# Rows scattered to expert regions per sequence, tiles loaded by register address, finished rows scattered to the output

### Which function is being tuned?

```python
k, pre = x @ Wz.T + bz, x @ Wh.T + bh
h[t] = sigmoid(-k[t]) * h[t-1] + sigmoid(k[t]) * g(pre[t])      # h[-1] = 0.5; g(v) = v + 0.5 if v >= 0 else sigmoid(v)
x = layernorm(x + h)
gates = softmax((x @ w_red) @ normalised(wg).T)                  # 8 experts
e, score = argmax(gates), max(gates)
o = gelu(x @ W1[e] + b1[e]) @ W2[e] + b2[e]
out = layernorm(x + score * o)
```

### What was edited?

The two groups go; tokens are routed sequence by sequence. Each expert has a region of 33 tiles in one DRAM buffer. Per sequence, TensorE makes 136 columns for each token in one matmul (the row without its mean, and the 8 gaps), ScalarE copies them and sums their squares, VectorE chooses the expert and adds the running count, and GpSimd scatters the raw rows (138 words: row, gaps, sum of squares, token number) into the regions. After sequence 4 a first list names 12 full tiles, and after sequence 7 a second one names the others, 36 tiles in all with a conditional rest of 3. SyncE loads each tile's rows and its expert's W1 by register address from the lists. Both normalisations are done in slot order; the second uses centred W2 and b2, so that no mean is needed, and an inverse square root by integer start and two steps on VectorE. b2 comes in through a bfloat16 matmul of three parts. GpSimd scatters the finished rows from slot order to the output; padding rows carry a token number out of bounds. Below are the parts that replace the table, the gathers and the two normalisations; the removed lines are those of the kernel above (`table`, `lanes`, `route_slots`, `gather_tokens`, `gather_outputs`, `add_b2`, `combine`, the stores of x and of the expert outputs).

```diff
+TG = TB + 1
+REGION = NT + 1
+PAD_TILE = E * REGION
+SLOT_ROWS = (PAD_TILE + 1) * P
+S1 = 4
+N1 = 12
+assert N1 * P <= (S1 + 1) * S - E * (P - 1) + P - 1
+SG = (N + E * (P - 1)) // P
+MAIN = NT + E // 2
+REST = SG - MAIN
+N2 = SG - N1
+Q = MAIN // 2
+QUADS = MAIN // 4
+assert MAIN % 4 == 0 and N1 % 4 == 0
+GAP, SSQ, ID = C, C + E, C + E + 1
+W = C + E + 2
+NO_ROW = 1 << 20
...
+            sp.wait_ge(pad_ready, 2)
+            sp.dma_start(slots_dram[PAD_TILE * P:(PAD_TILE + 1) * P, :], pad[:, :]).then_inc(padded, 16)
+            def load_rows(rows, i):
+                sp.dma_start(xg[:, i, :], slots_dram[bass.ds(rows * P, P), :]).then_inc(xg_done[batch_of(i)], 16)
+            def load_w1(e, i):
+                if i >= W1_RING:
+                    sp.wait_ge(up_done, (i - W1_RING) // 2 + 1)
+                sp.dma_start(w1x[:, i % W1_RING, :].rearrange("c (o h) -> c o h", o=1),
+                             w1_d[bass.ds(e, 1), :, :].rearrange("o c h -> c o h")).then_inc(w1_done[(i // 2) % (W1_RING // 2)], 16)
+            def load_tiles(a):
+                rows = numbers(ENG.SP, trow[0:1, a:a + 4], PAD_TILE)
+                e = numbers(ENG.SP, texp[0:1, a:a + 4], E - 1)
+                for i in range(4):
+                    load_rows(rows[i], a + i)
+                for i in range(4):
+                    load_w1(e[i], a + i)
+            sp.wait_ge(list_done[0], 1)
+            sp.wait_ge(scat_done[0], 16 * TB * (S1 + 1))
+            for a in range(0, N1, 4):
+                load_tiles(a)
+            sp.wait_ge(list_done[1], 1)
+            ends = numbers(ENG.SP, prow[0:1, :], PAD_TILE * P - P)
+            for e in range(E):
+                sp.dma_start(slots_dram[bass.ds(ends[e], P), :], pad[:, :]).then_inc(padded, 16)
+            sp.wait_ge(scat_done[1], 16 * TB * (B - 1 - S1))
+            sp.wait_ge(padded, 16 * (E + 1))
+            for a in range(N1, MAIN, 4):
+                load_tiles(a)
+            with sp.If(used_tiles(ENG.SP) > MAIN):
+                rows = numbers(ENG.SP, trow[0:1, MAIN:SG], PAD_TILE)
+                e = numbers(ENG.SP, texp[0:1, MAIN:SG], E - 1)
+                for i in range(REST):
+                    sp.dma_start(xg[:, MAIN + i, :], slots_dram[bass.ds(rows[i] * P, P), :]).then_inc(r_x, 16)
+                    sp.dma_start(r_w1[:, i, :].rearrange("c (o h) -> c o h", o=1),
+                                 w1_d[bass.ds(e[i], 1), :, :].rearrange("o c h -> c o h")).then_inc(r_w, 16)
+                sp.wait_ge(r_stored, 16 * REST)
+            sp.wait_ge(out_stored, 16 * MAIN)
...
+            def to_rows(s):
+                pe.wait_ge(s_done, s + 1)
+                if s == 0:
+                    pe.wait_ge(to_row_ready, 2)
+                else:
+                    pe.wait_ge(copied, s)
                 for j in range(TB):
+                    last = nc.tensor.matmul(row_tile(j), sT[:, s % RING, j * P:(j + 1) * P], to_row[:, :], start=True, stop=True)
+                last.then_inc(row_done, 1)
...
+            def rank(s):
+                pe.wait_ge(incl_done, s + 1)
                 if s == 0:
+                    pe.wait_ge(count_w_ready, 1)
+                out = route_ps[:, RANK:RANK + E * TB].rearrange("p (e t) -> p e t", e=E)
+                nc.tensor.matmul(out, before, oh[:, :, 1:TG], start=True, stop=False)
+                nc.tensor.matmul(out, ones, incl[:, :, 1:TG], start=False, stop=True).then_inc(rank_done, 1)
+            def count():
+                nc.tensor.matmul(route_ps[:, COUNT:COUNT + E], ones, incl[:, :, TB], start=True, stop=True).then_inc(counted, 1)
...
+            def down_tile(o, hid, e):
+                for k in range(K):
+                    nc.tensor.matmul(o, hid[:, k, :], w2f[:, bass.ds(e * H + k * C, C)], start=(k == 0), stop=False)
+                return nc.tensor.matmul(o, cb[0:3, CB_ONES:CB_ONES + P], b2p[:, bass.ds(e * C, C)], start=False, stop=True)
...
+            gates(1)
+            for s in range(B):
+                to_rows(s)
+                if s + 2 < B:
+                    gates(s + 2)
+                rank(s)
+                if s in (S1, B - 1):
+                    count()
...
+            def keep_rows(s):
+                act.wait_ge(row_done, s + 1)
+                nc.scalar.copy(pay[:, tiles(s), 0:C + E].rearrange("p (a b) c -> p a b c", a=2), row_all).then_inc(copied, 1)
+                act.wait_ge(copied, s + 1)
+                if s:
+                    act.wait_ge(squared, s)
+                for j in range(TB):
+                    last = nc.scalar.activation(junk[:, j, :], pay[:, s * TB + j, 0:C], ACT.Square,
+                                                accum_out=pay[:, s * TB + j, SSQ:SSQ + 1])
+                last.then_inc(squared, 1)
...
+            def squares(q):
+                act.wait_ge(q_done, q + 1)
+                if q >= 2:
+                    act.wait_ge(sq_done, q - 1)
+                for j in range(2):
+                    i = 2 * q + j
+                    last = nc.scalar.activation(junk2[:, i % 4, :], qy[:, i, :], ACT.Square, accum_out=ssq2[:, i:i + 1])
+                last.then_inc(sq_done, 1)
...
+            sigmoids(0)
             for s in range(B):
+                if s + 1 < B:
+                    sigmoids(s + 1)
+                keep_rows(s)
+                if s >= 1:
+                    for n in range((s - 1) * W2_PART, min(s * W2_PART, E * K)):
+                        centre_w2(n)
...
+            def scatter_rows(s):
+                pool.wait_ge(slot_done, s + 1)
+                pool.wait_ge(copied, s + 1)
+                pool.wait_ge(squared, s + 1)
+                if s == 0:
+                    pool.wait_ge(ids_ready, 1)
+                for t in range(s * TB, (s + 1) * TB):
+                    nc.gpsimd.indirect_dma_start(out=slots_dram, out_offset=bass.IndirectOffsetOnAxis(ap=slot[:, t:t + 1], axis=0),
+                                                 in_=pay[:, t, :], in_offset=None).then_inc(scat_done[stage(s)], 16)
+            def store_tile(i, stored):
+                nc.gpsimd.indirect_dma_start(out=out_d, out_offset=bass.IndirectOffsetOnAxis(ap=xg_id[:, i, :], axis=0),
+                                             in_=qy[:, i, :], in_offset=None, bounds_check=N - 1, oob_is_err=False).then_inc(stored, 16)
+            for s in range(B):
+                scatter_rows(s)
+            for i in range(MAIN):
+                if i % 4 == 0:
+                    pool.wait_ge(y_done, i // 4 + 1)
+                store_tile(i, out_stored)
...
+            ROUTE = 5
+            def choose(s):
+                c = ROUTE * s
+                gap = pay[:, tiles(s), GAP:GAP + E]
+                dve.wait_ge(copied, s + 1)
+                nc.vector.reduce_max(mx[:, :], gap, AX.X).then_inc(rc, 1)
+                dve.wait_ge(rc, c + 1)
+                nc.vector.tensor_tensor(gap, gap, over(mx[:, :], E), ALU.subtract).then_inc(gap_done, 1)
+                dve.wait_ge(gap_done, s + 1)
+                nc.vector.scalar_tensor_tensor(out=key[:, :, :], in0=gap, scalar=0.0,
+                                               in1=cf[:, CF_DESC:CF_DESC + TB * E].rearrange("p (t e) -> p t e", e=E),
+                                               op0=ALU.is_equal, op1=ALU.mult).then_inc(rc, 1)
+                dve.wait_ge(rc, c + 2)
                 nc.vector.reduce_max(kmx[:, :], key[:, :, :], AX.X).then_inc(rc, 1)
+                dve.wait_ge(rc, c + 3)
+                nc.vector.tensor_tensor(oh[:, :, 1:TG].rearrange("p e t -> p t e"), key[:, :, :], over(kmx[:, :], E),
                                         ALU.is_equal).then_inc(rc, 1)
+                dve.wait_ge(rc, c + 4)
+                if s == 0:
+                    dve.wait_ge(oh_base, 1)
                 nc.vector.tensor_tensor_scan(incl[:, :, :].rearrange("p e t -> p (e t)"), cf[:, CF_RESET:CF_RESET + E * TG],
                                              oh[:, :, :].rearrange("p e t -> p (e t)"), 0.0, ALU.mult, ALU.add).then_inc(incl_done, 1)
+            def place(s):
+                dve.wait_ge(rank_done, s + 1)
+                if s in (S1, B - 1):
+                    dve.wait_ge(counted, 1 if s == S1 else 2)
+                nc.vector.tensor_tensor(rsel[:, :, :], route_ps[:, RANK:RANK + E * TB].rearrange("p (e t) -> p e t", t=TB),
+                                        oh[:, :, 1:TG], ALU.mult).then_inc(rc, 1)
+                if s < B - 1:
+                    nc.vector.tensor_copy(oh[:, :, 0], incl[:, :, TB]).then_inc(oh_base, 1)
+                dve.wait_ge(rc, ROUTE * s + 5)
+                with nc.allow_low_precision(reason="slots are whole numbers below 2**24"):
+                    nc.vector.reduce_sum(slot[:, tiles(s)], rsel[:, :, :].rearrange("p e t -> p t e"), AX.X).then_inc(slot_done, 1)
...
+            LN1, SCORE = RSQRT + 3, 5
+            def first_norm(a, b, chain, c, zgap_sem):
```

(189 more changed lines are left out.)

960 lines of the change are left out of this document (294 added, 666 removed).

### What did one profiled run look like?

How to read it: one execution, slowest core, us unless ns; L and a number is a source line. 1 busy time by engine, 2 the same in 40 slices (tenths; PEclk the granted TensorE clock), 3 DMA queues, 4 the chain that set the end, 5 groups by cost and what they waited for, 6 DMA issues and landing times.

```text
span 138.1 us, 2276 instructions
## 1 busy us (share of the span) xinstructions
PE 83.2 (60%) x530; PEld 67.8 (49%) x530; DVE 93.4 (68%) x369; ACT 79.5 (58%) x209; POOL 89.2 (65%) x100
## 2 busy tenths in 40 slices
PE   0899996197696991959999999999800000000000
PEld 0345656125254891959999999999700000000000
DVE  1269998995999968882667846543269578664562
ACT  4159672973547547575766866776685650550540
POOL 3034359632788798888777777777778777877700
PEclk9999996555868655589999999999995555555555
DMA  4999993063112120728544354554442445244334
GB/s 120 284 314 349 337 297 107 0 204 104 38 38 59 38 57 19 177 48 229 126 113 113 107 147 97 135 99 141 110 136 57 129 120 133 75 112 116 109 81 114
DMA packets 20653, 17.93 MB, mean 130 GB/s; under 512 B 2192, under 2 KB 17568, under 8 KB 20640
## 3 DMA queue, kind: packets, MB, share of 16 engines
q1 hardware_dynamic: 18336, 13.06, 31.7%
q0 software_dynamic: 2304, 4.72, 14.5%
HBM read 10.56 MB, written 7.21 MB: 129 GB/s over the span
## 4 chain that ended last, share of the span: by engine, by line
POOL 37%; DVE 26%; issue 14%; PE 14%; DMA 4%; ACT 1%; POOLq 1%; SPq 0%; DVEq 0%
POOL og L680 21%; POOL xg L666 17%; DVE h L759 6%; DVE zcand L752 3%; PE bank L334 3%; PE bank L403 3%; DVE st L769 3%; DVE cand L746 2%; DVE sT L766 2%; DMA og<-expert_out_rows,slot 2%; DMA xT<-xT_dram 2%; PE bank L324 2%; PE bank L312 1%; PE bank L313 1%; PE bank L421 1%
## 5 line engine op out<-in xcount | busy, mean ns | idle before, releaser
L666 POOL DMA_INDIRECT xg<-x_rows,gidx x40 | 41.6, 1039 | 16.5 <-issue 11.6
L680 POOL DMA_INDIRECT og<-expert_out_rows,slot x32 | 30.3, 946 | 9.8 <-issue 9.8
L564 ACT ACTIVATE hgT<-bank,b 128x128 f32<-128x128 f32 x80 | 22.7, 367 | 11.4 <-PE bank L403 10.8
L421 PE MATMUL bank<-w,hgT 128*128 x160 | 22.2, 284 | 2.2 <-ACT hgT L564 2.2
L403 PE MATMUL bank<-xgT,w1x 128*128 128x128 f32 x160 | 23.2, 292 | 0.0
L421 PEld LDWEIGHTS bank<-w,hgT 128*128 128x128 f32 x160 | 20.3, 199 | 2.6 <-issue 2.6
L403 PEld LDWEIGHTS bank<-xgT,w1x 128*128 128x128 f32 x160 | 21.2, 206 | 0.4 <-ACT xgT L537 0.4
L933 DVE TENSOR_TENSOR osb<-bank,b 128x128 f32<-128x128 f32 x40 | 9.7, 285 | 13.3 <-PE bank L421 13.3
L957 DVE SCALAR_TENSOR_TENSOR og<-og,score,x 128x128 f32<-128x128 f32 x32 | 10.9, 343 | 10.4 <-DMA og<-expert_out_rows,slot 9.3
L530 ACT ACTIVATE og<-og,nmr,rstd 128x128 f32<-128x128 f32 x28 | 11.6, 481 | 7.0 <-DVE nmr L972 7.0
L312 PE MATMUL bank<-xT,gate_w 128*128 128x512 f32 x16 | 12.2, 856 | 4.1 <-DMA xT<-xT_dram 4.1
(11 more groups left out here) (99 smaller groups left out, 134.0 us busy)
## 6 DMA issues: line engine op xcount, KB each, us to landing
expert_out_rows<-osb SPq DMA_DIRECT2D x20, 128.0 KB
xT<-xT_dram SPq DMA_DIRECT2D x8, 256.0 KB, 5.8
x_rows<-x SPq DMA_DIRECT2D x8, 256.0 KB, 2.6
out_dram<-og SPq DMA_DIRECT2D x6, 256.0 KB, 2.3
w<-w_dram SPq DMA_DIRECT2D x1, 1024.0 KB, 10.6
xg<-x_rows,gidx POOLq DMA_INDIRECT x40, 3.1
ch<-ch_dram SPq DMA_DIRECT2D x1, 604.0 KB, 6.7
b<-b_dram SPq DMA_DIRECT2D x1, 512.0 KB, 4.8
```

The source lines that it names most:

```text
L421: last = nc.tensor.matmul(o, hgT[:, q % 2, j, k, :], w2f[:, bass.ds(e[j] * H + k * C, C)], start=(k == 0), stop=(k == H // P - 1))
L564: last = nc.scalar.activation(hgT[:, q % 2, j, k, :], hT_ps[q % 2][:, (j * (H // P) + k) * P:(j * (H // P) + k + 1) * P], ACT.Gelu, bias=b ...
L666: nc.gpsimd.indirect_dma_start(out=xg[:, first_tile(q) + j, :], out_offset=None, in_=x1_dram[g], in_offset=bass.IndirectOffsetOnAxis(ap=gi ...
L680: nc.gpsimd.indirect_dma_start(out=og[:, i, :], out_offset=None, in_=o_dram[g], in_offset=bass.IndirectOffsetOnAxis(ap=slot[:, g, t:t + 1] ...
```

### How fast was the old version?

| | us |
|---|---|
| time, median of 3 (lowest to highest) | 140.32 (139.20 to 141.49) |
| span of the profiled execution | 138.1 |
| busy: TensorE, VectorE, ScalarE, GpSimd | 83.2, 93.4, 79.5, 89.2 |
| share of the chain that ended last: GpSimd, VectorE, issue, TensorE, DMA | 37%, 26%, 14%, 14%, 4% |

### What did the forecast say?

After a serial sequence loop to 66 us and first finished tiles at 77, the larger engine need, 5.3 us per four tiles, leads to 119; scatters and landing to 128, time 2 us above the span: 130 us, range 119 to 143.

### Faster or slower?

The edit cost 29.7% of the run time.

The changed kernel takes 182.13 us (median of 4 runs, 180.77 to 186.94), against 140.44 us for the kernel before: a ratio of 1.297, 95% interval [1.286, 1.308]. The profiled execution took 181.85 us with a span of 180.1 us. Some executions here are slower by a per cent or more at a lower granted clock; the ratios leave them out, so a median can stand a little above its ratio, and the profiles shown of the runs with the next input ahead, alone and with more changes, are of such slower executions.

The account below looks back on a forecast made before the run.

Parts of the forecast that it names:

- The step that failed: Expert stage: each four tiles cost the larger of GpSimd's 5.0 us and ScalarE's or VectorE's need, 5.3 us with stalls.
- The start of the stage: After the sequence loop: second list, first norms and scores, first residuals near 71 us, first four finished tiles near 77 us.
- the loop over sequences: Routing at the kernel's start: a serial chain, 6.8 us for each sequence, starting at 11 us and ending near 66 us.
- The end: After the ninth set of four tiles at 119 us: four scatters and a landing, ending at 128 us.
- GpSimd: Set the end before, about 1.25 us per indirect DMA; now 5.0 us of scatters per sequence, 36 scatters (45 us) at the end.
- The rival that was named: Lower TensorE clock and loads holding back 16 tiles: 8 us in the loop, 10 behind, 148 us; slower had chance 0.18.

### Why was the prediction wrong?

The forecast was 130 us, faster by 7%; measured were 182.1 us, slower by 30%.

**Main cause.** In the expert stage VectorE and TensorE wait for each other once for every four tiles, because of the order of their queues: typically 10.43 us for a turn, 11.5 on average over six, where TensorE, the busiest engine, needs 5.4 (twice 2.69 us for a pair at full clock). The runs that show it changed only orders, against the 182.1 us. With VectorE's order alone altered, so that the next four inputs are normalised before, not behind, the second normalisation of finished tiles, the kernel took 164.25 us. With TensorE's order alone altered, the transposes behind the products that do not need them, it took 169.38 us. With the order of the row and weight loads altered (and one batch of tiles split), but neither of those two orders, it took 186.86 us.

**The step that failed** is the one that gave each four tiles "the larger of GpSimd's 5.0 us and what ScalarE and VectorE need", 5.3 us with some stalls. A maximum of busy times holds only if the engines run beside each other, and TensorE, with 5.4 us at full clock, does not stand in this one at all. Here a dependence goes from the residual through VectorE's queue to the next input, to the transposes, through TensorE's queue to the products of two pairs and back. It was there to be read: in the diff normalize(t + 1) comes after finish(t - 2), and in TensorE's loop, which keeps the order of the kernel before, x_transpose(q + 2) comes before up(q + 1) and down(q). From the first four finished tiles (89.0 us) to the last (164.3 us) 75.3 us passed, where eight times 5.3, or 42.4, were forecast: 33 of the 52 us of error. Six turns of the ring are 68.9 us of it.

**The start of the stage**: the loop over sequences was put to end near 66 us, and the last slots were ready at 63.6; that step held. The first residual was put at 71 us and came at 76.8, the first four finished tiles at 77 and came at 89.0. TensorE had the transposes of the third pair in its queue ahead of other products and waited 3.1 us for an input that VectorE made at 71.8 us, behind the second list and a batch of norms and scores; the second normalisation of the first four tiles stood behind the residuals of the next four. That is 12 us more of the error; its cause is read from the profile, and no run changed the start alone.

**The end**: four stores and a landing, 9 us, were forecast behind the last finished tiles; 15.8 us passed. The last three sets of tiles were finished within 6.4 us (157.9 to 164.3), and GpSimd, idle before, had 12 stores to do at 1.29 us each: the last ended at 174.2, 9.9 us after the last finished tiles. The span ended 5.9 us later, in which the trace shows only the last landing (2.3 us from its issue in the median). That is the other 7 us.

**GpSimd** was rightly seen as the limit of the kernel before, at 1.25 us for each indirect transfer, and its 32 scatters did fit into the loop. (Its last gather ended at 129.7 us, not at 127 as the prediction read it; the sum does not use that.) Its removal from the chain was worth nothing, since the new ring was longer: GpSimd waited 60.4 us for VectorE.

**The rival that was named**, a lower clock and loads held back, gave slower: 8 us in the loop, 10 us behind it, 148 us. The loop ended on time although its clock was 0.75 to 0.77 from 15 to 60 us. In the ring's six turns seven pairs ran at a low clock, 1.3 to 2.1 us longer than the 2.69 at 1.00, about 12 us together; six of them came behind a wait of TensorE of 3.5 to 5.5 us. With VectorE's order altered as above those waits were 1.30 us late in the stage and the clock there was 1.00, so there this cost went with the ring's wait. But a shorter ring did not always bring the clock back: from 80 to 120 us it was 0.75 in the changed kernel, 0.87 with the second normalisation behind the next input, and 0.74 with the transposes behind the products. How much of the remaining time that costs is open. The loads did not limit the changed kernel, but stood close behind: with the inputs normalised four tiles earlier the kernel took 167.3 us with 10.8 us of waits for rows, and with rows loaded ahead of weights as well 159.2 us.

What is left is part of the design, of the clock or of order not yet found: with the inputs between the residuals, the batches of small operations behind them and the loads reordered, the kernel was still slower than before by a factor of 1.091 [1.078, 1.104]. Between the first and the last finished tiles it then took 50 us; before the first and after the last it had changed little. How this rest divides is open.

The Trainium skill (Perfetto Trace Analysis, section Optimization Strategy) says that a gap repeated for a stretch of the kernel, on the engine that should be saturated, can mean that there are too few buffers for the next tile. Here the repeated gap of 3.5 us before the transposes had another cause: the same buffers, with the second normalisation behind the next input, cut these waits from 32.3 to 22.2 us. No run had more buffers.

### What carries over to other kernels?

When a change lays out a new pipeline, write down each engine's queue in program order and follow one tile around it: a maximum of busy times is a lower bound, and the longest cycle through the queues is a lower bound too. Two waits of like size that name each other (A waits for B, B waits for A) with no engine full were the sign of such a ring here, and moving one short operation behind what the other engine waits for is a cheap way to test it. Expect the next limit just behind: here the loads, worth 8 us once the ring was loosened; what came after them was not settled.

### What did the runs show of the hardware?

- SyncE's register-addressed loads are issued about 0.52 us apart (82.69, 83.22, 83.74 above), so the eight loads of four tiles with their two reads of the list take 4.9 us (77.00 to 81.88 us with the input ahead): nearly the 5.4 us that TensorE needs at full clock for the same four tiles.
- A matmul of 3 rows in bfloat16 that adds the bias took 237 ns on average, a full 128-row float32 one beside it 336 ns, both over pairs at either clock; 36 of them were 8.5 us of TensorE.
- ScalarE's square with a sum along the row is two records, 303 ns and 189 ns for reading the sum, so here reading the sum took over half as much again as the square.
